# Two graph attention layers with residual and layer norm: when layer 2's weights are prepared and when the first loads are issued

### Which function is being tuned?

```python
def gat_layer(x, mask, W, a_src, a_dst, bias, concat):
    H, F = a_src.shape
    xl = (x @ W).reshape(B, N, H, F)
    asrc = jnp.einsum('bnhf,hf->bnh', xl, a_src)
    adst = jnp.einsum('bnhf,hf->bnh', xl, a_dst)
    e = jax.nn.leaky_relu(asrc[:, :, None, :] + adst[:, None, :, :], NEG_SLOPE)
    e = jnp.where(mask[..., None], e, NEG_INF)
    attn = jax.nn.softmax(e, axis=1)
    out = jnp.einsum('bsdh,bshf->bdhf', attn, xl)
    out = out.reshape(B, N, H * F) if concat else out.mean(axis=2)
    return out + bias
mask = (adj > 0) | jnp.eye(N, dtype=bool)[None]
h = jax.nn.elu(gat_layer(x, mask, W1, att_src1, att_dst1, b1, concat=True))   # W1 256 x 512
h = gat_layer(h, mask, W2, att_src2, att_dst2, b2, concat=False)              # W2 512 x 256
return _layernorm(x + h)
```

### What was edited?

- The score columns of W2 are no longer copied to `w2`, cast by ScalarE in step 4 and subtracted by GpSimd in step 4. VectorE makes the high and the low part of them itself from PSUM, in its step 4.
- TensorE makes the score columns in two pieces, heads 0 and 1 in step 2, heads 2 and 3 in step 3, where two dummy matmuls go. The column sums move from step 5, after the product, to step 4, after `combine1`.
- SyncE's queue: W1's first half stands ahead of xT(0). SyncE waits until W1T and the attention vectors have landed, and then issues all the other loads; the two bias broadcasts move from ScalarE's queue to behind this wait, and xT(1) stands ahead of W2.
- VectorE makes the low part of W1's second half ahead of W1's score columns. The dummy matmuls at the start are 6, not 8.

```diff
--- before.py
+++ after.py
@@ -29,7 +29,7 @@
     F, H, _ = att1_cols.shape
     HF = H * F
     DO = W2.shape[1]
-    WARM = 8
+    WARM = 6
     assert N == P and F == P and D % P == 0 and DO == D
     KC = D // P
     assert KC == 2
@@ -60,7 +60,7 @@
         w1_hi = sb("w1_hi", [P, KC, HG, GW], F32R)
         w1_lo = sb("w1_lo", [P, KC, HG, GW], F32R)
         w1T = sb("w1T", [P, H, KC, P])
-        w2 = sb("w2", [P, H, W2C])
+        w2 = sb("w2", [P, H, DO])
         w2_hi = sb("w2_hi", [P, H, W2C], F32R)
         w2_lo = sb("w2_lo", [P, H, W2C], F32R)
         bias1 = sb("bias1", [P, HG, GW])
@@ -243,14 +243,18 @@
                     store((t - STORE) // PAIR)
 
             sp.dma_start(w1T[:, 0:HH].rearrange("p h c k -> p (h c k)"), W1T[:, 0:HH * D]).then_inc(w1T_in, 16)
+            sp.dma_start(w1[:, 0].rearrange("p j n -> p (j n)"), W1[0:P]).then_inc(w1_first_in, 16)
             load_xT(0)
-            sp.dma_start(w1[:, 0].rearrange("p j n -> p (j n)"), W1[0:P]).then_inc(w1_first_in, 16)
+
+            sp.wait_ge(w1T_in, 16 * 3)
             load_adj(0)
-            sp.dma_start(w2[:, :, 0:DO], W2.rearrange("(h p) n -> p h n", p=P)).then_inc(w2_in, 16)
+            sp.dma_start(b1_all[:].rearrange("p j n -> p (j n)"), b1.partition_broadcast(P)).then_inc(b1_in, 16)
             load_xT(1)
+            sp.dma_start(w2[:], W2.rearrange("(h p) n -> p h n", p=P)).then_inc(w2_in, 16)
             load_adj(1)
             load_xT(2)
             load_adj(2)
+            sp.dma_start(b2_all[:], att2_b2[2 * D:3 * D].partition_broadcast(P)).then_inc(b2_in, 16)
             for t in range(0, STEPS):
                 step(t)
             for s in y_out:
@@ -293,9 +297,8 @@
                     nc.gpsimd.tensor_tensor(hT_lo[:, g % 2, heads], hT[:, g % 2, heads], hT_hi[:, g % 2, heads].bitcast(F32),
                                             ALU.subtract).then_inc(h_lo_done, 1)
 
-            def low_w2(heads, columns):
-                nc.gpsimd.tensor_tensor(w2_lo[:, heads, columns], w2[:, heads, columns], w2_hi[:, heads, columns].bitcast(F32),
-                                        ALU.subtract).then_inc(w2_ready, 1)
+            def low_w2(h):
+                nc.gpsimd.tensor_tensor(w2_lo[:, h, 0:DO], w2[:, h], w2_hi[:, h, 0:DO].bitcast(F32), ALU.subtract).then_inc(w2_ready, 1)
 
             def step(t):
                 if live(t + 1):
@@ -310,10 +313,7 @@
                     low_h(t - 6)
                 if 1 <= t < 1 + H:
                     pool.wait_ge(w2_hi_ready, 1)
-                    low_w2(slice(t - 1, t), slice(0, DO))
-                if t == H:
-                    pool.wait_ge(w2_hi_ready, 2)
-                    low_w2(slice(0, H), slice(DO, W2C))
+                    low_w2(t - 1)
                 if live(t - 7):
                     mask_scores2(t - 7)
 
@@ -407,23 +407,18 @@
                     leaky2(t - 7)
                 if t == 0:
                     act.wait_ge(w2_in, 16)
-                    nc.scalar.copy(w2_hi[:, :, 0:DO], w2[:, :, 0:DO]).then_inc(w2_hi_ready, 1)
+                    nc.scalar.copy(w2_hi[:, :, 0:DO], w2[:]).then_inc(w2_hi_ready, 1)
                 if t == 1:
                     act.wait_ge(att2_made, 1)
                     nc.scalar.copy(att2_cols[:], ps_xl2[:, 0:2 * KC].rearrange("p (s c) -> p s c", s=2)).then_inc(att2_done, 1)
                     for c in range(KC):
                         act.wait_ge(w2T_made, c + 1)
                         nc.scalar.copy(w2T[:, c], (ps_pT, ps_u)[c][:, :, :]).then_inc(w2T_done, 1)
-                if t == 4:
-                    act.wait_ge(w2_scores_ready, 1)
-                    nc.scalar.copy(w2_hi[:, :, DO:W2C], w2[:, :, DO:W2C]).then_inc(w2_hi_ready, 1)
 
             act.dma_start(att1[:], att1_cols).then_inc(w1T_in, 16)
             act.dma_start(w1T[:, HH:H].rearrange("p h c k -> p (h c k)"), W1T[:, HH * D:H * D]).then_inc(w1T_in, 16)
             act.dma_start(w1[:, KC - 1].rearrange("p j n -> p (j n)"), W1[P:D]).then_inc(w1_in, 16)
-            act.dma_start(b1_all[:].rearrange("p j n -> p (j n)"), b1.partition_broadcast(P)).then_inc(b1_in, 16)
             act.dma_start(att2_rows[:], att2_b2[0:2 * D].rearrange("(k p) -> k p", p=P)).then_inc(att2_in, 16)
-            act.dma_start(b2_all[:], att2_b2[2 * D:3 * D].partition_broadcast(P)).then_inc(b2_in, 16)
             act.wait_ge(consts_ready, 6)
 
             nc.scalar.activation(table_loaded[:], minus_one[:], ACT.Prelu, alpha=NEG_SLOPE)
@@ -438,8 +433,11 @@
         @block.vector
         def _(dve):
             def layer2_scores():
-                dve.wait_ge(w2_scores_made, 1)
-                nc.vector.tensor_copy(w2[:, :, DO:W2C], ps_xl2[:, 0:2 * H].rearrange("p (h s) -> p h s", h=H)).then_inc(w2_scores_ready, 1)
+                dve.wait_ge(w2_scores_made, HG)
+                scores = ps_xl2[:, 0:2 * H].rearrange("p (h s) -> p h s", h=H)
+                nc.vector.tensor_copy(w2_hi[:, :, DO:W2C], scores).then_inc(w2_scores_ready, 1)
+                dve.wait_ge(w2_scores_ready, 1)
+                nc.vector.tensor_tensor(w2_lo[:, :, DO:W2C], scores, w2_hi[:, :, DO:W2C].bitcast(F32), ALU.subtract).then_inc(w2_scores_ready, 1)
 
             def layer2_bias():
                 dve.wait_ge(b2_in, 16)
@@ -537,7 +535,7 @@
                     layer_norm(t - 12)
                 if live(t - 1):
                     xl_out(t - 1)
-                if t == 3:
+                if t == 4:
                     layer2_scores()
                 if live(t - 8):
                     max2(t - 8)
@@ -565,6 +563,8 @@
             nc.vector.memset(bias1[:], 0.0).then_inc(bias1_cleared, 1)
             dve.wait_ge(w1_in, 16)
             nc.vector.tensor_copy(w1_hi[:, KC - 1, :, 0:HH * F], w1[:, KC - 1]).then_inc(w1_hi_ready, 1)
+            dve.wait_ge(w1_hi_ready, 1)
+            low_w1(KC - 1).then_inc(w1_ready, 1)
             dve.wait_ge(w1_scores_made, 1)
             nc.vector.tensor_copy(w1_score_columns(w1_hi), ps_w1_scores).then_inc(w1_hi_ready, 1)
             dve.wait_ge(w1_hi_ready, 2)
@@ -572,14 +572,14 @@
                                     ALU.subtract).then_inc(w1_ready, 1)
             dve.wait_ge(w1_hi_first_ready, 1)
             low_w1(0).then_inc(w1_ready, 1)
-            low_w1(KC - 1).then_inc(w1_ready, 1)
             for t in range(FIRST, STEPS):
                 step(t)
 
         @block.tensor
         def _(pe):
             def layer2_column_sums():
-                pe.wait_ge(w2_ready, H + 1)
+                pe.wait_ge(w2_scores_ready, 2)
+                pe.wait_ge(w2_ready, H)
                 for h in range(H):
                     nc.tensor.matmul(ps_z2[:, 0:W2C], ones_r[:], w2_hi[:, h, :], start=(h == 0), stop=False)
                     last = nc.tensor.matmul(ps_z2[:, 0:W2C], ones_r[:], w2_lo[:, h, :], start=False, stop=(h == H - 1))
@@ -599,10 +599,10 @@
                         last = nc.tensor.transpose((ps_pT, ps_u)[c][:, h, :], w2[:, h, c * P:(c + 1) * P], ident[:])
                     last.then_inc(w2T_made, 1)
 
-            def layer2_scores():
+            def layer2_scores(heads):
                 pe.wait_ge(att2_done, 1)
                 pe.wait_ge(w2T_done, KC)
-                for h in range(H):
+                for h in heads:
                     for c in range(KC):
                         last = nc.tensor.matmul(ps_xl2[:, 2 * h:2 * h + 2], w2T[:, c, h], att2_cols[:, :, c], start=(c == 0), stop=(c == KC - 1))
                 last.then_inc(w2_scores_made, 1)
@@ -648,14 +648,14 @@
 
             def product2_first(g):
                 if g == 0:
-                    pe.wait_ge(w2_hi_ready, 2)
+                    pe.wait_ge(w2_hi_ready, 1)
+                    pe.wait_ge(w2_scores_ready, 2)
+                    pe.wait_ge(w2_ready, H)
                 after(pe, xl2_done, g)
                 pe.wait_ge(h_hi_done, g + 1)
                 product2(hT_hi[:, g % 2], w2_hi, first=True)
 
             def product2_rest(g):
-                if g == 0:
-                    pe.wait_ge(w2_ready, H + 1)
                 product2(hT_hi[:, g % 2], w2_lo)
                 for j in range(HG):
                     pe.wait_ge(h_lo_done, HG * g + j + 1)
@@ -701,11 +701,9 @@
                 if t == 1:
                     w2_transposes()
                 if t == 2:
-                    layer2_scores()
+                    layer2_scores(range(0, HH))
                 if t == 3:
-                    keep_busy(2)
-                if t == 5:
-                    layer2_column_sums()
+                    layer2_scores(range(HH, H))
                 if live(t - 6):
                     product2_rest(t - 6)
                 if live(t - 8):
@@ -714,6 +712,8 @@
                     logits2(t - 7)
                 if live(t - 4):
                     combine1(t - 4)
+                if t == 4:
+                    layer2_column_sums()
                 if live(t - 3):
                     attn1_transpose(t - 3)
                 if live(t):
```

### What does the profiler show before the change?

The page is one execution under the profiler, slowest core; times in us unless marked ns, Lnnn a source line. Parts: engine busy times, 40 slices in busy tenths (PEclk is TensorE's granted clock), DMA queues, the critical chain, the costliest instruction groups (busy, mean ns, idle before and its releaser), DMA issues.

```text
span 368.1 us, 9310 instructions
## 1 busy us (share of the span) xinstructions
PE 356.0 (97%) x2893; PEld 347.6 (94%) x2893; DVE 316.3 (86%) x874; ACT 330.7 (90%) x1225; POOL 305.6 (83%) x623
## 2 busy tenths in 40 slices
PE   8989999999999999999999999999999999999982
PEld 8879999999999999999999999999999999999870
DVE  2666788999889998998999999889889988999895
ACT  2679999999999999999999999999999999999951
POOL 2769888998988999889888988989899898876961
PEclk9999999999999999999999999999999999999996
DMA  7722212333322233332122333322233211111012
GB/s 231 267 75 74 74 35 67 100 102 102 102 70 66 69 102 102 100 102 96 50 70 90 102 102 101 102 72 69 65 100 102 74 58 59 32 57 53 36 59 85
DMA packets 20024, 31.93 MB, mean 87 GB/s; under 512 B 2308, under 2 KB 7048, under 8 KB 19976
## 3 DMA queue, kind: packets, MB, share of 16 engines
q1 hardware_dynamic: 19248, 30.42, 25.4%
q10 hardware_dynamic: 728, 0.92, 0.9%
HBM read 22.94 MB, written 8.39 MB: 85 GB/s over the span
## 4 chain that ended last, share of the span: by engine, by line
PE 88%; ACT 4%; DVE 3%; issue 2%; DMA 1%; POOL 1%; POOLq 0%; DVEq 0%; ACTq 0%
PE ps_xl L645 23%; PE ps_xl L620 23%; PE ps_u L670 14%; PE ps_zp L683 7%; PE ps_l L641 7%; PE ps_zp L614 7%; PE ps_l L677 2%; PE ps_z L691 2%; ACT prob L358 1%; ACT lrelu L352 1%; DMA w1T<-in_W1T_dram 1%; PE ps_zp L732 1%; DVE resid L526 1%; DVE hT L498 0%; PE ps_xl L607 0%
## 5 line engine op out<-in xcount | busy, mean ns | idle before, releaser
L293 POOL TENSOR_TENSOR hT_lo<-hT,hT_hi 128x256 fp32r<-128x256 f32 x128 | 94.0, 754 | 28.9 <-ACT hT_hi L363 27.7
L358 ACT ACTIVATE prob<-lrelu,negmax 128x128 f32<-128x128 f32 x256 | 102.8, 418 | 0.0
L279 POOL TENSOR_SCALAR attn<-prob,rden 128x128 f32<-128x128 f32 x256 | 90.4, 372 | 5.3 <-DVE rden L519 3.3
L352 ACT ACTIVATE lrelu<-ps_zp,xl 128x128 f32<-128x128 f32 x256 | 73.4, 378 | 1.1 <-PE ps_zp L683 1.0
L670 PE MATMUL ps_u<-attn1T,xl 128*128 128x128 f32 x512 | 67.7, 275 | 0.1
L670 PEld LDWEIGHTS ps_u<-attn1T,xl 128*128 128x128 f32 x512 | 62.2, 192 | 0.4 <-DVE hT L498 0.4
L526 DVE SCALAR_TENSOR_TENSOR resid<-ps_l,rden,x_sb 128x256 f32<-128x256 f32 x64 | 31.0, 484 | 29.2 <-PE ps_l L641 29.0
L358 ACT ACTIVATION_READ_ACCUMULATOR prob<-lrelu,negmax 128x1 f32 x256 | 54.5, 213 | 0.0
L645 PE MATMUL ps_xl<-w_hi,hT_hi 128*128 128x258 f32 x256 | 53.1, 329 | 0.0
L267 POOL TENSOR_TENSOR xT_lo<-xT_sb,xT_hi 128x256 fp32r<-128x256 f32 x64 | 46.7, 729 | 3.4 <-DVE w_lo L452 3.2
L487 DVE TENSOR_TENSOR masked<-ps_xl,mask 128x512 f32<-128x512 f32 x64 | 42.4, 662 | 7.8 <-PE ps_xl L620 7.8
(11 more groups left out here) (77 smaller groups left out, 828.8 us busy)
## 6 DMA issues: line engine op xcount, KB each, us to landing
xT_sb<-in_xT_dram SPq DMA_DIRECT2D x32, 256.0 KB, 2.8
x_sb<-in_x_dram SPq DMA_DIRECT2D x32, 256.0 KB, 2.7
out_dram<-y_sb SPq DMA_DIRECT2D x32, 256.0 KB, 2.0
adj_sb<-in_adj_dram SPq DMA_DIRECT2D x32, 128.0 KB, 2.1
w<-in_W_dram SPq DMA_DIRECT2D x1, 512.0 KB, 8.2
w1T<-in_W1T_dram SPq DMA_DIRECT2D x1, 256.0 KB, 2.9
w1T<-in_W1T_dram ACTq DMA_DIRECT2D x1, 256.0 KB, 3.9
w<-in_W_dram SPq DMA_DIRECT2D x1, 256.0 KB, 5.4
```

The lines of the kernel that those rows point to most:

```text
L279: last = nc.gpsimd.tensor_scalar(attn1[:, g % 3, h], prob1[:, g % 2, h], rden1[:, g % 3, h:h + 1], 1.0, ALU.mult, ALU.mult)
L293: nc.gpsimd.tensor_tensor(hT_lo[:, g % 2, heads], hT[:, g % 2, heads], hT_hi[:, g % 2, heads].bitcast(F32), ALU.subtract).then_inc(h_lo_do ...
L352: last = nc.scalar.activation(lrelu1[:, g % 3, h], ps_z1[:, h, :], ACT.Prelu, bias=xl[:, g % LR, h // HH, target:target + 1], alpha=NEG_SLOPE)
L358: return nc.scalar.activation(prob1[:, b, h], lrelu1[:, g % 3, h], ACT.Exp, bias=negmax1[:, b, h:h + 1], accum_out=den1[:, b, h:h + 1])
```

### How long did it take before?

| | |
|---|---|
| median of 3 runs | 369.3 us (369.27 to 370.93) |
| profiled execution | 369.91 us, span 368.1 us |
| TensorE matmul / weight load busy | 356.0 us (97%) / 347.6 us (94%) |
| ScalarE / VectorE / GpSimd busy | 330.7 us (90%) / 316.3 us (86%) / 305.6 us (83%) |
| moved by DMA | 31.93 MB, mean 87 GB/s |
| chain that ended last, by engine | TensorE 88%, ScalarE 4%, VectorE 3%, issue 2%, DMA 1%, GpSimd 1% |

### What was predicted before the run?

The prediction took the end to be set by when TensorE's full stretch begins and by TensorE's work; 0.6 + 0.44 + 1.5 + about 0.1 = 2.6 us off 369.3 gave 366.7 us, range 365.6 to 368.3.

### Did it help?

Faster: a run takes 0.56% less time than it did.

The kernel after takes 367.97 us (median of 6 runs, 367.36 to 368.95), the kernel before 369.68 us beside it (6 runs, 369.27 to 370.93). The ratio on record is 0.9944, 95% interval 0.9922 to 0.9965: 2.1 us faster by the ratio, 1.7 us by the two medians. The profiled execution of after is the slowest of its six, 368.95 us with a span of 367.1 us.

The account below looks back on a forecast made before the run.

Parts of the forecast that it names:

- The premise: From about 31 to about 355 us TensorE never runs dry, so this stretch's beginning and TensorE's work set the end.
- The term: Fill, 20 to 30 us: GpSimd's 2.74 us wait and TensorE's idle gaps behind it go, about 1.5 of 1.66 us back.
- The two pieces and the dropped dummies: Fill, W2's score matmuls: split in two, about 0.1 us in the sum; two dropped dummy matmuls, 0.44 us.
- The column sums: Fill: they fit in step 4, since their inputs are ready by then; no gain of their own given.
- the next limit: Fill: ScalarE, full from 20 to 25 us, may keep half of the 1.5 us gain, which bounds the range above.
- The start: Before 8 us: half of W1's low part made while TensorE makes the scores, about 0.6 us off the path.
- W1T's landing: Start: the loads held back are queued behind W1T, which gives its landing nothing or 0.3 us.
- way to slower: Held loads make W2 land late; ScalarE's cast of it delays the whole fill some 4 us: 371.2 us; slower 0.04.
- the sum: Whole change: start 0.6, dropped dummies 0.44, idle gaps 1.5 and about 0.1, together 2.6 us off 369.3.

### Why was the prediction right in its range and wrong in a step?

The kernel after took 367.97 us beside 369.68 us, 1.7 us less by the medians; the forecast was 2.6 us. The new handling of W2 alone took 366.77 us beside 369.82 us, and the new start on top of it took about 1.2 us back. The premise, that the end is set by when TensorE's full stretch begins, held: from layer 2's first product to the end it took 337.1 us after and 336.8 us before, with TensorE full up to 340 us in before and idle for only 0.58 us from there to 355 us.

**The main cause** of the gain is that a wait of GpSimd is gone. In before, GpSimd stood idle in step 4 for 2.74 us, in order, ahead of a 0.21 us subtraction that needed a 0.22 us cast which ScalarE did last in its step. Behind it lay the attention weights of graph 1, for which TensorE waited 1.6 us. With this wait alone taken away (VectorE splits the score columns of W2 from PSUM) the kernel took 367.35 us beside 369.93 us, ratio 0.9927 (0.9905 to 0.995), and the way from the first masked scores to layer 2's first product fell from 20.77 to 18.70 us. That the wait would go, and with it TensorE's gaps, was forecast rightly. The forecast took 1.5 us back out of 1.66 us of idle time of TensorE between 20 and 30 us; in the trace the way became 2.07 us shorter. TensorE's idle time on it fell by 1.60 us, near the forecast. The term was too small because TensorE's busy time, not counted, fell by 0.47 us too, for the same work. The interruption had split the four transposes of graph 1's attention weights into two bursts of 0.44 us, where they took 0.60 us in one, and had kept them from starting 0.16 us ahead of the end of the matmuls before them, as they did without it.

**The two pieces and the dropped dummies** were put at about 0.1 and 0.44 us. Added to the kernel without the wait they shortened the same way by 0.41 us, to 18.29 (366.64 us). The size is right; it is that of the dropped dummies, and nothing is shown for the pieces, which were not run without them. **The column sums** were said to fit in step 4; moving them changed that way by 0.03 us. **ScalarE** was named as the next limit that may keep half of the gain. It kept none: from 20 to 30 us TensorE is full in the kernel after (10.00 of 10.00 us).

**The start was wrong.** It was forecast to give 0.6 us, since half of the subtraction that makes W1's low part runs while TensorE makes W1's scores, and W1T's landing nothing or 0.3 us. It gave nothing and cost something. With the new W2 handling and the old start the kernel took 366.77 us, with the whole change 367.97 us. With the new start alone (8 dummies) it took 370.21 us against 369.82, ratio 1.0003 (0.9986 to 1.002). The runs showed three things in its place:

- Six dummy matmuls, not eight, end at 4.1 us and leave TensorE idle for 1.12 us before W1T lands at 5.2 us. In the profiled execution of after the 16 score matmuls of W1 then took 3.78 us, 236 ns each, at about the pace of the dummies before them (12 matmuls in 2.93 us), and the first masked scores came at 11.82 us, 1.33 us later than before. The forecast did not price the two dropped dummies of the start at all. With only this changed in the kernel with the new W2 handling and the old start, five of six executions took 368.09 to 368.55 us, against a median of 366.77 us without it. With only this changed in before, nine of 12 executions took 370.67 us or more; of the 52 of before, 16 took 370.9 or more.
- The subtraction put first took 1.10 us, not 0.68, because GpSimd was at work on xT, and stands ahead of the cast of the score columns in VectorE's order. Where TensorE's scores took only 2.05 us, TensorE idled 1.10 us for that cast. Where they took 2.67 us, the order did give time (first masked scores at 10.13 us, against 10.49). With the held loads, 8 dummies and scores of 2.05 us, the first masked scores came at 10.60 us with the subtraction first and at 9.95 us with it behind, where W1T had landed 0.18 us sooner. So in these profiles its sign depends on TensorE's pace, which the forecast took as fixed.
- W1T landed no earlier for the held loads in after (the scores that need it start at 5.23 us against 5.17). Over all profiles they start at 5.03 to 5.23 us with held loads, and at 5.17 to 5.30 us or, in two of six, at 5.83 and 5.84 us without. W2's cast on ScalarE began at 11.93 us, not 10.89. The forecast's way to slower was that this late cast delays everything behind it by some 4 us, for 371.2 us in all. (That figure sets about 2.1 us of gains against the 4; with the 2.6 us of the sum it would be 370.7.) The lateness cost nothing to be seen: with the new start alone the cast began at 12.41 us, and the way from the first masked scores to layer 2's first product was 20.76 us, against 20.77. A cost of the held loads that was not forecast is the bias of layer 1: in the profile that reached the first masked scores soonest (9.95 us) its late landing kept TensorE idle for 0.20 us.

**What stays open:** with 8 dummies put back into the kernel after, it took 368.08 us, no less than after, though its profiled execution showed the early start. So in the kernel with all of the new start the dummies are not shown to be the loss of 1.2 us; for the old start the counts above show a loss by them. Added alone to the new W2 handling (366.77 us), neither the held loads (367.67 us) nor the low part first (366.9 us) is shown to change the time. Held loads and low part first together, with 8 dummies, were run on the old W2 handling (370.21 us) and in after with 8 dummies (368.08 us), and what they cost together is not taken apart.

That the time fell in the range is in part luck. It reached up to 368.3 us because ScalarE might keep half of the gain, and ScalarE kept none. By the profiled executions the way to layer 2's first product gave 0.5 us more than forecast and the start about 1.9 us less, and these two errors went opposite ways.

### What carries over to other kernels?

A tiny instruction late in one engine's order, on which another in-order engine waits, can cost the distance and not its duration: look for the longest idle entry of an engine off the critical path and ask what stands behind it. Work moved ahead of a wait is free only if it ends before the wait does, in the quickest execution of the other engine. Before judging a change of one or two microseconds from two profiles, compare many times of both: the 52 executions of before lie in two groups, 369.0 to 370.0 us and 370.9 to 372.0 us, and one profile shows one of them.

### What did the runs show of the hardware?

**TensorE's pace at the start differs between executions.** The 16 score matmuls of W1 took 2.05, 2.67 to 2.79, 3.39 or 3.78 us in the profiles, that is 128 to 236 ns each. The granted clock of 0 to 10 us reads 1.00 in before and after alike, so that column doesn't show it. 236 to 128 ns is a ratio of 1.84; that it stems from the engine's two levels, 1.2 and 2.4 GHz, is likely and not shown. With eight dummies TensorE was busy from 1.2 to between 4.7 and 5.0 us ahead of the scores, and they took 2.05 to 2.79 us; the two profiles with six had 1.12 and 1.73 us idle and took 3.78 and 3.39 us. The idle time alone does not tell it: with eight dummies and 0.86 us idle, where W1T landed at 5.83 us, the scores took 2.05 us. The Trainium skill (TensorE: Matmul & The Clock Gate, What's actually happening) says that slow is the default state, that activity releases it, and that the same kernel shows different numbers of slow matmuls from run to run. The traces agree with 2.05 and 2.79 us for the same eight dummies.

**The clock at the end also differs.** This is the last stretch of the kernel with GpSimd's wait alone gone and of the kernel with the new W2 handling and the old start, in that order (stretch and length, busy of PE, PEld, DVE, ACT, POOL; clock; DMA share; GB/s):

```profile
350.00:360.00 10.00, 7.36 (x42) 5.47 (x41) 8.72 (x30) 4.94 (x17) 5.27 (x9) 0.91 0.15 54
```

```profile
350.00:360.00 10.00, 6.78 (x38) 4.65 (x37) 8.55 (x29) 4.42 (x17) 4.55 (x8) 1.00 0.15 54
```

TensorE is sparsely used here, and in the first the granted clock fell before its last matmuls, which then took longer. They are, in the same order:

```profile
359.57 1.22 PE L639 MATMUL ps_l<-xl,prob2T 128*128 128x256 f32 x2 [0.35 <-ACT prob2T L337]
```

```profile
358.72 0.70 PE L638 MATMUL ps_l<-xl,prob2T 128*128 128x256 f32 x2 [0.35 <-ACT prob2T L336]
```

From layer 2's first product to the end of the span the first took 337.2 us and the second 336.4; 0.52 us of this lies in the group shown. Over the executions the mean granted clock goes from 0.989 to 0.994. Of the kernel with GpSimd's wait alone gone, the two at 0.989 took 368.13 and 368.25 us and the four at 0.993 or 0.994 took 366.99 to 367.49 us.

**VectorE and GpSimd hold each other up in these operations.** In after, VectorE's subtraction of two SBUF tensors was issued at 6.97 us, beside a GpSimd subtraction of 6.74 to 7.52 us, and lasted 1.10 us, where the like one at 9.35 us lasted 0.68; GpSimd's next cast (7.46 us) lasted 0.86, not 0.40. The excess of each, 0.42 and 0.46 us, is about what was left of the other's instruction (0.55 and 0.61 us). The Trainium skill (SBUF — State Buffer, SBUF: two separate sides) says that the two share a port pair as an exclusive lock for a VectorE operation with two SBUF inputs against a GpSimd one that reads SBUF, held for the whole instruction. The traces agree within these tenths.
